# Attention outputs kept with features on partitions: stored unscaled with their sums of exponentials, scaled in the cross stage by inverted sums spread by DMA, no transposes of the outputs

## What was changed

Attention's output of four heads stays as `pv` makes it. `o_sb` has two buffers, each is stored at once to `o_dram`, now laid out as batch, head, 32 rows, tokens, of which 16 rows are features and the 17th the sum. The transposes, reciprocals and scalings of attention are gone. For batches 0 to 2 the sums are read back during the next batch, inverted by one 128x128 reciprocal, and stored to `rden_dram`; the cross stage does this for the last batch. The cross stage loads features on partitions (four transfers for each batch), loads the inverted sums spread over the 16 rows of each head (four more), and multiplies the two on VectorE; the high and low parts are made from the result in SBUF, with no transpose. The banks are dealt out anew without those steps. Some semaphores are merged, with their counts shifted.

```diff
-            at += [(t + 4 * g + 5.6, "pv", r, g), (t + 4 * g + 7.75, "o_t", r, g)]
+            at += [(t + 4 * g + 5.6, "pv", r, g), (t + 4 * g + 7.0, "o_out", r, g)]
...
+    for b in range(B - 1):
+        t = HR * PER_BATCH * (b + 1)
+        at += [(t + 5.5, "den_in", b), (t + 6.5, "den_inv", b), (t + 7.5, "den_out", b)]
...
-    general = [s for s in plan if s[0] in ("proj_q", "proj_k", "proj_v", "max_t", "o_t", "entry_w", "entry_v", "entry_s")]
+    general = [s for s in plan if s[0] in ("proj_q", "proj_k", "proj_v", "max_t", "entry_w", "entry_v", "entry_s")]
...
-    vector_plan = later(plan, times, ("proj_q", "proj_k", "o_t", "entry_v", "entry_s", "split_x"), ("proj_v", "max_t", "entry_w"), 0.4)
+    vector_plan = later(plan, times, ("proj_q", "proj_k", "entry_v", "entry_s", "split_x"), ("proj_v", "max_t", "entry_w"), 0.4)
...
-        o_sb = sb("o_sb", [P, T], F32)
-        o_n = sb("o_n", [P, 2, TILES, FR], F32)
-        r_den = sb("r_den", [P, 2, TILES, 4], F32)
+        o_sb = sb("o_sb", [P, 2, T], F32)
+        den = sb("den", [P, P], F32)
...
-                if kind == "o_t" and step[2] == GROUPS - 1:
-                    sp.wait_ge(norm_done, GROUPS * (r + 1))
-                    sp.dma_start(o_dram[r // PER_BATCH, :, (r % PER_BATCH) * FR:(r % PER_BATCH + 1) * FR].rearrange("(i p) f -> p i f", p=P),
-                                 o_n[:, r % 2]).then_inc(o_stored[r % 2], 16)
+                if kind == "o_out":
+
+                    g = GROUPS * r + step[2]
+                    sp.wait_ge(o_copied, g + 1)
+                    h = (HR * r + 4 * step[2]) % HEADS
+                    sp.dma_start(o_dram[r // PER_BATCH, h:h + 4].rearrange("h d t -> (h d) t"), o_sb[:, g % 2]).then_inc(o_stored[g % 2], 16)
+                if kind == "den_in":
+
+                    for i in range(2):
+                        sp.wait_ge(o_stored[i], 16 * GROUPS * PER_BATCH * (r + 1) // 2)
+                    if r:
+                        sp.wait_ge(den_moved, 16 * 2 * r)
+                    sp.dma_start(den[:], o_dram[r, :, DK].rearrange("h (c t) -> h c t", t=P)).then_inc(den_moved, 16)
+                if kind == "den_out":
+                    sp.wait_ge(den_inv, r + 1)
+                    sp.dma_start(rden_dram[r].rearrange("h (c t) -> (h c) t", t=P), den[:]).then_inc(den_moved, 16)
             for i in range(2):
-                sp.wait_ge(o_stored[i], 16 * ROUNDS // 2)
+                sp.wait_ge(o_stored[i], 16 * GROUPS * ROUNDS // 2)
+            sp.wait_ge(den_moved, 16 * 2 * (B - 1))
...
                     act.wait_ge(pv_done, g + 1)
-                    if g >= 1:
-                        wait_full(act, ("o_t", (g - 1) // GROUPS, (g - 1) % GROUPS))
-                    act.activation(o_sb[:], ps_o[:], ACT.Copy).then_inc(o_copied, 1)
+                    if g >= 2:
+                        act.wait_ge(o_stored[g % 2], 16 * (g // 2))
+                    act.activation(o_sb[:, g % 2], ps_o[:], ACT.Copy).then_inc(o_copied, 1)
...
+                if kind == "den_inv":
+                    dve.wait_ge(den_moved, 16 * (2 * r + 1))
+                    dve.reciprocal(den[:], den[:]).then_inc(den_inv, 1)
...
-                if kind == "o_t":
-
-                    g = GROUPS * r + step[2]
-                    ps, (bank, nth) = wait_full(dve, step), bank_of[step]
-                    heads = ps[:].rearrange("p (i h c) -> p i h c", i=TILES, h=4)
-                    dve.reciprocal(r_den[:, g % 2], heads[:, :, :, DK]).then_inc(den_done, 1)
-                    if r >= 2 and step[2] == 0:
-                        dve.wait_ge(o_stored[r % 2], 16 * (r // 2))
-                    dve.wait_ge(den_done, g + 1)
-                    for i in range(TILES):
-                        last = dve.tensor_tensor(
-                            o_n[:, r % 2, i, step[2] * 64:(step[2] + 1) * 64].rearrange("p (h d) -> p h d", h=4),
-                            heads[:, i, :, 0:DK], r_den[:, g % 2, i].unsqueeze(2).broadcast_to([P, 4, DK]), ALU.mult)
-                        if i == TILES - 1:
-                            last.then_inc(norm_done, 1)
-                    dve.wait_ge(norm_done, g + 1)
-                    dve.sem_inc(g_free[bank], 1)
...
-                if kind == "o_t":
-                    g = GROUPS * r + step[2]
-                    ps, full = take_bank(step)
-                    pe.wait_ge(o_copied, g + 1)
-                    for i in range(TILES):
-                        mm = pe.transpose(ps[:, i * P:(i + 1) * P], o_sb[:, i * P:(i + 1) * P], c.id_f[:])
-                    mm.then_inc(full, 1)
...
-    bank_of = {s: (n % 8, n // 8) for n, s in enumerate(plan)}
+    pe_plan = [s for s in plan if s[0] != "o_t"]
+    bank_of = {s: (n % 8, n // 8) for n, s in enumerate(pe_plan)}
...
-        on_sb = sb("on_sb", [P, 2, TILES, D], F32)
+        on_sb, den_sb = sb("on_sb", [P, 2, KC, T], F32), sb("den_sb", [P, 2, KC, T], F32)
+        den = sb("den_l", [P, P], F32)
...
-            sp.dma_start(on_sb[:, 0], o_dram[0].rearrange("(i p) f -> p i f", p=P)).then_inc(on_in[0], 16)
+            def load_o(b):
+
+                per = HEADS // KC
+                for k in range(KC):
+                    heads = o_dram[b, k * per:(k + 1) * per]
+                    sp.dma_start(on_sb[:, b % 2, k], heads[:, 0:DK]).then_inc(on_in[b % 2], 16)
+                    sp.dma_start(den_sb[:, b % 2, k], rden_dram[b, k * per:(k + 1) * per].unsqueeze(1).broadcast_to([per, DK, T])
+                                 ).then_inc(on_in[b % 2], 16)
+
             sp.dma_start(wx_raw[:, 0], wxq_t.rearrange("(k p) n -> p k n", p=P)).then_inc(wx_in, 16)
             sp.dma_start(wx_raw[:, 1], wxk_t.rearrange("(k p) n -> p k n", p=P)).then_inc(wx_in, 16)
             sp.dma_start(bias[:, 0:1], bxq).then_inc(wx_in, 16)
             sp.dma_start(bias[:, 1:2], bxk).then_inc(wx_in, 16)
             sp.dma_start(c_raw[:], ctx_t[0].rearrange("(k p) t -> p k t", p=P)).then_inc(c_in, 16)
 
+            load_o(0)
             sp.dma_start(x_sb[:, 1], wo_t.rearrange("(k p) n -> p k n", p=P)).then_inc(wo_in, 16)
             sp.dma_start(x_sb[:, 0], x[0].rearrange("(i p) f -> p i f", p=P)).then_inc(x_in[0], 16)
-            sp.dma_start(on_sb[:, 1], o_dram[1].rearrange("(i p) f -> p i f", p=P)).then_inc(on_in[1], 16)
+            sp.dma_start(den[:], o_dram[B - 1, :, DK].rearrange("h (c t) -> h c t", t=P)).then_inc(den_moved, 16)
+            load_o(1)
+            sp.wait_ge(den_inv, 1)
+            sp.dma_start(rden_dram[B - 1].rearrange("h (c t) -> (h c) t", t=P), den[:]).then_inc(den_moved, 16)
...
                     sp.wait_ge(t_lo_done, KC * (turn_no[("o_t", b)] + 1))
-                    sp.dma_start(on_sb[:, b % 2], o_dram[b + 2].rearrange("(i p) f -> p i f", p=P)).then_inc(on_in[b % 2], 16)
+                    if b + 2 == B - 1:
+                        sp.wait_ge(den_moved, 32)
+                    load_o(b + 2)
...
-                    act.wait_ge(full[bank], nth + 1)
+                    if kind == "o_t":
+                        act.wait_ge(div_done, b + 1)
+                    else:
+                        act.wait_ge(full[bank], nth + 1)
...
-                    act.activation(t_hi[:, n % 2, k], ps[bank][:], ACT.Copy).then_inc(t_hi_done, 1)
+                    src = on_sb[:, b % 2, k] if kind == "o_t" else ps[bank][:]
+                    act.activation(t_hi[:, n % 2, k], src, ACT.Copy).then_inc(t_hi_done, 1)
...
+            def divide(b):
+
+                dve.wait_ge(on_in[b % 2], 16 * 2 * KC * (b // 2 + 1))
+                dve.tensor_tensor(on_sb[:, b % 2], on_sb[:, b % 2], den_sb[:, b % 2], ALU.mult).then_inc(div_done, 1)
...
+                if step == ("o_t", 0, 0):
+                    divide(0)
+                if kind == "a_t" and b and step[2] == 0:
+                    divide(b)
+                if step == ("kx", 0):
+                    dve.wait_ge(den_moved, 16)
+                    dve.reciprocal(den[:], den[:]).then_inc(den_inv, 1)
...
-                    dve.tensor_tensor(t_lo[:, n % 2, k], ps[bank][:], t_hi[:, n % 2, k].bitcast(F32), ALU.subtract).then_inc(t_lo_done, 1)
+                    src = on_sb[:, b % 2, k] if kind == "o_t" else ps[bank][:]
+                    dve.tensor_tensor(t_lo[:, n % 2, k], src, t_hi[:, n % 2, k].bitcast(F32), ALU.subtract).then_inc(t_lo_done, 1)
...
-                if kind in ("o_t", "x1_t", "x2_t", "a_t"):
+                if kind in ("x1_t", "x2_t", "a_t"):
                     k = step[2]
                     if k == 0:
                         if kind == "a_t":
                             pe.wait_ge(map_done, TILES * (b + 1))
-                        elif kind == "o_t":
-                            pe.wait_ge(on_in[b % 2], 16 * (b // 2 + 1))
                         else:
                             pe.wait_ge(norm_done, TILES * (norm_no[("o_proj" if kind == "x1_t" else "mix", b)] + 1))
-                    src = e_sb[:] if kind == "a_t" else (on_sb if kind == "o_t" else x_sb)[:, b % 2]
...
```

(94 more changed lines are left out.)

## What the kernel has to compute

```python
x = _layernorm(x + _L0_attn_ref(x, Wq, Wk, Wv, Wo))   # attention, below
x = _layernorm(x + _L0_xattn_ref(x, ctx, ...))        # cross
x = _layernorm(x + _L0_ffn_ref(x, ...))               # experts

# in _L0_attn_ref
probs = jax.nn.softmax(scores, axis=-1)
out = jnp.einsum('bhnrc,bhncd->bhnrd', probs, vw)
out = out.reshape(B, H, T, dk).transpose(0, 2, 1, 3).reshape(B, T, D)
return out @ Wo.T
```

## Baseline

| | |
|---|---|
| time, median of 3 runs | 948.78 us (946.24 to 951.04) |
| time of the profiled execution | 949.55 us |
| its span | 946.7 us |
| TensorE (PE) busy | 713.8 us, 75% |
| VectorE (DVE) busy | 556.8 us, 59% |
| ScalarE (ACT) busy | 334.9 us, 35% |
| GpSimd (POOL) busy | 185.9 us, 20% |
| DMA | 121.14 MB, mean 128 GB/s |
| granted clock | 0.89 of full, mean |

### Its profile

One profiled execution on the slowest core, in us unless ns is written; L12 is line 12 of the kernel. 1 busy time (PEld: TensorE's weight loads), 2 busy tenths in 40 slices (PEclk: granted clock), 3 DMA queues, 4 the chain that ended last, 5 costly groups with the idle time before them and its releaser, 6 DMA issues. The chain is left out here.

```text
span 946.7 us, 14608 instructions
## 1 busy us (share of the span) xinstructions
PE 713.8 (75%) x4933; PEld 545.6 (58%) x4933; DVE 556.8 (59%) x1971; ACT 334.9 (35%) x589; POOL 185.9 (20%) x184
## 2 busy tenths in 40 slices
PE   4569898898989989998948788888731299999300
PEld 3437576575767657675526666666621278888300
DVE  5366666666766776667317676777649922222265
ACT  4105344343444434435623323222145433333113
POOL 2000110001012233332011010101012332231384
PEclk9789899998999999899969999999955599999755
DMA  6657566764568665544061131111035355555476
GB/s 221 134 117 157 145 146 173 172 138 139 138 164 181 131 126 108 112 83 59 25 227 63 67 93 63 45 45 44 21 136 161 105 159 167 164 166 146 123 243 210
DMA packets 68986, 121.14 MB, mean 128 GB/s; under 512 B 14067, under 2 KB 37363, under 8 KB 65843
## 3 DMA queue, kind: packets, MB, share of 16 engines
q1 hardware_dynamic: 56323, 101.08, 39.5%
q0 software_dynamic: 10288, 18.75, 8.5%
q10 hardware_dynamic: 2304, 0.40, 0.3%
HBM read 75.66 MB, written 44.04 MB: 126 GB/s over the span
## 5 line engine op out<-in xcount | busy, mean ns | idle before, releaser
L468 DVE CUSTOM_DVE_ANT_0 masked<-ps_s,mask 128x256 bf16<-128x256 f32 (+1 forms) x512 | 172.0, 386 | 131.8 <-PE ps_s L590 125.6
L404 ACT ACTIVATE probs<-ps_e 128x512 f32<-128x512 f32 (+1 forms) x256 | 125.3, 543 | 102.2 <-PE ps_e L616 87.9
L590 PE MATMUL ps_s<-k_st,q_st 96*128 96x256 bf16 (+1 forms) x512 | 88.3, 271 | 36.1 <-DVE n_max L468 26.3
L609 PE MATMUL ps_e<-q_st,k_st 99*128 99x256 bf16 (+1 forms) x512 | 93.9, 265 | 1.4 <-DMA q_st<-m_part 1.0
L1276 DVE TENSOR_TENSOR l_lo<-ps_x,l_hi 128x512 fp32r<-128x512 f32 x39 | 27.0, 691 | 98.4 <-ACT l_hi L1177 98.4
L345 POOL DMA_INDIRECT s_dram<-e_value,e_index x32 | 50.8, 1588 | 119.0 <-DMA s_dram<-e_value,e_index 106.5
L590 PEld LDWEIGHTS ps_s<-k_st,q_st 96*128 96x128 bf16 x512 | 35.9, 100 | 60.8 <-DVE n_max L468 37.9
L609 PEld LDWEIGHTS ps_e<-q_st,k_st 99*128 99x128 bf16 x512 | 48.7, 100 | 28.5 <-issue 5.7
L652 PE MATMUL ps_o<-probs,v_sb 128*17 128x256 f32 (+1 forms) x1024 | 59.9, 378 | 0.3 <-ACT probs L404 0.3
L1142 POOL DMA_INDIRECT xg<-x_dram,pair_token x39 | 38.8, 995 | 90.2 <-PE ps_x L1328 76.0
L577 PE MATMUL ps_g<-x_hi,w_hi 128*128 128x512 f32 x128 | 41.7, 452 | 15.9 <-ACT x_hi L370 11.5
(11 more groups left out here) (224 smaller groups left out, 1486.9 us busy)
## 6 DMA issues: line engine op xcount, KB each, us to landing
parts_dram<-parts SPq DMA_DIRECT2D x32, 384.0 KB, 2.6
y_dram<-s_raw SPq DMA_DIRECT2D x39, 256.0 KB, 2.0
s_dram<-x_raw SPq DMA_DIRECT2D x16, 512.0 KB, 4.8
s_raw<-s_dram SPq DMA_DIRECT2D x16, 512.0 KB, 4.1
k_st<-parts_dram SPq DMA_DIRECT2D x16, 384.0 KB, 5.8
q_st<-parts_dram SPq DMA_DIRECT2D x16, 384.0 KB, 7.4
x_raw<-in_x_t SPq DMA_DIRECT2D x4, 1024.0 KB, 12.0
k_st<-parts_dram SPq DMA_DIRECT2D x16, 256.0 KB, 7.8
```

Source lines behind the costliest of these rows:

```text
L404: act.activation(probs[:, head % SLOTS, c0:c1], ps_e[e % 3][:, 0:c1 - c0], ACT.Exp).then_inc(exp_done, 1)
L468: last = dve.tensor_tensor_reduce(out=masked[:, s % 2, n * width:(n + 1) * width], in0=ps_s[s % 2][:, n * width:(n + 1) * width], in1=mask ...
L590: mm = pe.matmul(ps[:, n * width:(n + 1) * width], q_st[0:ROWS, r % STACKS, h, i * P:(i + 1) * P], k_st[0:ROWS, r % STACKS, h, (i + 1) * P ...
L609: mm = pe.matmul(ps_e[e % 3][:, c0:c0 + width], k_st[0:MROWS, r % STACKS, h, j * P:(j + 1) * P], q_st[0:MROWS, r % STACKS, h, j * P:j * P ...
```

## Forecast, written ahead of the run

Attention, where most of the change acts, was taken as bound by TensorE (busy 90.75 of 100 us). Terms -19 - 1.6 + 1 + 7 = -13 took 948.8 to about 936 us, 8 times in 10 between 926 and 946.

## On the chip

New time over old: 1.042, so slower.

The changed kernel takes 990.01 us (median of 4 runs, 980.37 to 991.77) against 948.34 us before: 1.042 times as long, interval 1.034 to 1.049. It is 41.7 us slower, where 936 us were forecast.

The account below looks back on a forecast made before the run.

Parts of the forecast that it names:

- Attention, forecast 20.6 us shorter: Attention: 19 us gained by removing transposes from TensorE's order, plus 1.6 us behind the last copy.
- 32 groups of four transposes: Attention, in TensorE's own order: at 0.63 us for the last group, 20 us of work go.
- the work behind the last copy: End of attention: transposes, reciprocal and scaling from 475.6 until 477.2 us go, 1.6 us gained.
- such a wait of VectorE for a transfer: Cross stage entry: VectorE's inversion of the last sums waits for a queued transfer; part of the 1 us added.
- The gain from the transposes: Attention: 20 us of TensorE work and most of 8.9 us of bank waits go, partly absorbed; 19 us counted.
- The entry of the cross stage, forecast 1 us longer: Transposes of 3.56 us go, but the first scaling waits for eight transfers, now 2 MB; about even, 1 us added.
- The later batches, forecast 7 us longer: Batches 1 to 3: the 128x2048 multiply lengthens VectorE's chain to the last low part by 2.3 us each time.
- The way to the slower side: Score-maxima-exponential chain holds attention: only 6 us gained, cross stage loses 12 us, time 955 us; chance of slower 0.06.

## Review

### Why the prediction was wrong

The main cause of the 41.7 us: the change brought in three delays that the forecast put at nothing or too low. VectorE waits in attention for the sums that are read back, the new loads at the entry of the cross stage are slow, and each later batch has a multiply in the chain to its output projection. With the inversion placed later, loads of another shape and the multiply moved ahead of the mix, all at once, the kernel took 940.2 us: 49.8 us came back, against a loss of 41.7, and it took 0.988 of the time of the kernel before beside it (952.5 us, interval 0.983 to 0.994).

- **Attention, forecast 20.6 us shorter, became 11.0 us longer.** The forecast took away 32 groups of four transposes (20 us) and the work behind the last copy, and put the inversion of the sums in attention at nothing. VectorE meets it one head behind the issue of the load that feeds it, which is queued behind six other loads; it waited 17.8 us in three goes, TensorE stood still for 6.15 to 8.20 us each time, and its granted clock fell (0.65 from 210 to 220 us). With the inversion four heads later in the plan the kernel took 964.1 us instead of 990.0 and attention ended 21.9 us sooner. This is the step that failed most: the work removed was read from rows, the wait added was not looked for. At the entry of the cross stage the forecast did name such a wait of VectorE for a transfer.
- **The gain from the transposes was over-sized.** With the wait gone attention is 10.9 us shorter than before (469.1 against 480.0 us), not 20.6. The rows said TensorE is busy 90.75 us of 100, and the forecast took its work as time. The rest is not the traffic of the sums: with that left out attention ended at 469.5 us. The traces show, from 75 to 475 us, that TensorE waits longer for VectorE's maxima (26.1 us with the inversion placed later, against 17.2 before) and that its mean granted clock is 0.93 instead of 0.96. That relief of TensorE turned into waits and a lower clock is read from them; no run tested it by itself, and how the rest is shared between the two stays open.
- **The entry of the cross stage, forecast 1 us longer, became 18.6 us longer.** The forecast counted 2 MB instead of 1, named no rate for the new loads and added 1 us. They ran at 187 to 209 GB/s against 346 before: each load is 8 heads of 16 rows. With the same bytes at the same places but 128 rows that follow one another the rate was 395 GB/s, the kernel took 971.8 us and the entry was 1.3 us longer than before. By the Trainium skill, page DMA: Bandwidth & Descriptors, section Why a DMA increments its semaphore by 16 and not by 1, the number of DMA engines is the largest up to 16 that divides the slowest dimension of both sides, so 8 of 16 here. The DMA share of 0.53 to 0.58 from 510 to 520 and from 530 to 540 us agrees; the stretch from 500 to 510 us, with a share of 1.05 at 209 GB/s, isn't explained by it. The outer count, the gaps between heads and the repeated rows of the sums were changed together, so which of them costs the rate is not shown.
- **The later batches, forecast 7 us longer, became 9.9 us longer.** The mechanism was right: the multiply of 2.26 us delays both parts of the outputs. The size was off. From the maps' transposes to those behind the projection each batch took 21.8 us instead of 17.9, 3.9 us more and not 2.3: TensorE stood 4.42 us, its granted clock behind that was 0.50, and the first four groups of four matmuls took 1.91 to 2.07 us instead of 1.09 to 1.20. Before, it stood 1.11 and 1.61 us with the outputs' transposes ahead of them, at a clock of 1.00. With the multiply moved to where VectorE waits for the mix the kernel took 976.3 us, and two of three stretches were back at 17.9 us.
- **The way to the slower side was named only in part.** It had attention held by the chain from scores to maxima to exponentials, with 6 us gained, and 12 us lost in the cross stage. Part of this came: with its wait gone attention gained 10.9 us and not 20.6, and the cross stage lost 28.5 us. A wait for a new transfer in attention was not among its causes, though VectorE's place in front of TensorE's score banks was in the waits of the kernel before (17.2 us from 75 to 475 us).

### What to carry to other kernels

A change that swaps work of an engine for a trip through DRAM is priced at the waits, not at the work: for each new wait ask which engine stands in order behind it, how many transfers are queued ahead of the one it waits for, and put the consumer far enough behind (here four heads more, and 26 us came back). Look at the shape of every new transfer: 8 heads by 16 rows moved at about half the rate of 128 rows that follow one another (209 against 395 GB/s from 500 to 510 us). And work taken from an engine is not time gained until the engine that it waits for is looked at: TensorE lost 20 us of transposes in attention, and 11 us came out of it.

### What the runs showed that was not expected

- A 64 KB load of the sums, issued last of seven, was about 9 us away: issued at 200.45, 317.08 and 434.56 us, waited for until 209.49, 325.72 and 443.75.
- A DMA share of 1 can stand beside a halved rate. From 500 to 510 us it was 1.05 both in the changed kernel, at 209 GB/s, and with loads of 128 rows that follow one another, at 395 GB/s. Where hardly any other transfers ran beside the slow loads the share did show it: 0.53 at 193 GB/s from 530 to 540 us. Why it was 1.05 in the first stretch is not shown; the GB/s column shows it in both.
- GpSimd's 128x4 addition of epsilon, 0.23 or 0.24 us in the other five of its eight turns, took 2.17 us in each of the three where VectorE multiplied two 128x2048 tiles in SBUF (from 576.57 us on in the first, the multiply from 576.40 to 578.66). The Trainium skill, page SBUF — State Buffer, section SBUF: two separate sides, says that the two engines share a pair of ports, that a VectorE instruction with two inputs in SBUF takes them against a GpSimd instruction that reads SBUF, and that the loser blocks for the whole instruction; these rows agree. It cost nothing in that batch, since VectorE came to the scaling only at 580.97 us, when GpSimd had long been done (579.87).
